# A sixteen-stage graph network on one Trainium2 core: degrees of the second group by TensorE, two loads on ScalarE's queue, four small last stores, new orders at both ends

## The chip, the cores and the metric

The kernel runs on one core of a Trainium2 chip. The metric is the device time of one execution in microseconds (us); the kernel before has a median of 603.62 us over 3 runs (603.27 to 603.69). The profile shows one execution of it. Its engines are named as the profile names them: PE (TensorE's matmuls), PEld (its weight loads), DVE (VectorE), ACT (ScalarE), POOL (GpSimd) and SP (SyncE, which here only issues DMAs).

## The reference

64 graphs of 128 nodes with 256 features each go through four layers, each followed by a residual and a layer norm. Cut to what is computed for one graph (`x` is 128x256, `adj` 128x128):

```python
x = norm(x + relu([x, adj @ x / max(deg, 1e-6)] @ W0.T))            # l0
h = norm(relu(Dn * (H @ (Be * (H.T @ (x @ W1.T)))) + b1))*gamma+beta # l1a
x = norm(x + x + Dn * (H @ (Be * (H.T @ (h @ W2.T)))) + b2)          # l1b, H = adj != 0
x = norm(x + adj @ (x @ W + b) / deg)                                # l2
x = norm(x + elu(softmax(where(adj > 0.5, leaky(x@Wa1 + (x@Wa2).T), -9e15), axis=1) @ (x @ W3)))  # l3
```

`deg` is the row sum of `adj`. The kernel multiplies the transposed adjacency by one over the degree, so it needs the inverse degrees of a graph as a row that is the same on all 128 partitions.

## The kernel before, in words

Nothing is looped over in the usual way. Each engine runs a list of small steps, one step for one graph `g`, and the steps of some eight graphs are in flight at once. A list has three parts: `fill()`, written out by hand for the first graphs; `step(s)`, the fixed order of the steady part (called for about 52 values of `s`, with a lag for each stage); and `drain()`, written out for the last graphs. An engine runs its list strictly in order; a step that waits on a semaphore holds all that stand behind it.

For one graph the steps are: `l0_project` and `l0_aggregate` (PE), `l0_residual` (DVE), the variance (ACT), the power to the minus a half and the scaled adjacency (POOL), then `conv1_aggregate`, `conv1_product`, `conv2_aggregate`, `conv2_product` for l1, `l2_aggregate`, `l2_product`, and `l3_sources`, `l3_aggregate`, `l3_product`, each with a rounding by ACT (`round_*`) and the remainder by DVE (`split_*`) ahead of the product. A product in float32 is made of three passes with rounded operands: high by high, high by low, low by high.

Graphs come in groups of four. SP loads a group's `adj` and `x` and stores a group's output, in one list with waits between. The inverse degrees of a group are 4 columns (`deg_inv`). Turning them into rows is done in two ways. For group 0, PE transposes each column, broadcast over 128 columns, into a PSUM bank (`first_degree_rows`, L438 to L447) and DVE multiplies the whole group in one instruction (`first_an`, L1228). For all others SP stores the 2 KB to memory and loads them back, broadcast over the partitions (`turn_degrees`, L349 to L356), and POOL multiplies graph by graph (`scale_adjacency`, L1948). SP's `turn_degrees(1)` stands ahead of the loads of group 2.

At the start there are also weights to prepare, woven into the fill lists: `w0` is loaded in two halves, rounded by ACT (L724) and split by DVE (L1148); `w1` is centred with column sums from PE (L414), rounded and split; for `w2`, DVE makes two weighted sums (`gamma_columns`, `beta_columns`, L1176), PE turns them into rows (`w2_constant_rows`, L419 to L425), DVE keeps and centres (`keep_rows`, L1203), ACT rounds (L788); for the last two layers the same with `layer_columns` (L1189), `layer_constant_rows` (L428), `keep_layer_rows` (L1212) and `round_wl`. One semaphore, `w2_rows_loaded`, counts the four loads of `w2`'s rows, gamma, beta and `b2`, and `gamma_columns` waits for all four.

Of the kernel before, what the change touches and what calls it, by code (L numbers as in the profile page):

```python
# [20 lines left out]
def build(nc, x, x_t, adj, adj_t, ident, w0_t, w1_t, b1, gamma_c, gamma, beta, w2_t, b2, w_l2, b_l2,  # L21
# [7 lines left out]
    with ExitStack() as ctx:  # L29
# [147 lines left out]
        w2_rows_loaded = sem("w2_rows_loaded")  # L177
        wl_loaded = sem("wl_loaded")
# [128 lines left out]
        def stage_from_group1(f, s, lag):  # L307

            if s - lag >= GROUP:
                stage(f, s, lag)  # L310
# [15 lines left out]
        def _(sp):  # L326
# [22 lines left out]
            def turn_degrees(n):  # L349

                i = n % 2
                sp.wait_ge(deg_inverted, n * GROUP + GROUP)
                sp.dma_start(degrees_dram[n], deg_inv[:, i]).then_inc(deg_stored, 16)
                sp.wait_ge(deg_stored, n * 16)
                sp.dma_start(deg_row[:, i], degrees_dram[n].partition_broadcast(P))\
                    .then_inc(deg_row_loaded[i], 16)  # L356
# [28 lines left out]
            turn_degrees(1)  # L385
# [6 lines left out]
            for n in range(G - 4, G):  # L392
                store(n)
            for i in range(2):
                sp.wait_ge(stored[i], G // 2 * 16 + 16)
# [3 lines left out]
        def _(pe):  # L399
# [28 lines left out]
            def layer_constant_rows():  # L428

                pe.wait_ge(wl_cols_made, 1)  # L430
                pe.wait_ge(an_ready, GROUP)
# [8 lines left out]
            def first_degree_rows():  # L440


                pe.wait_ge(ident_loaded, 16)
                pe.wait_ge(deg_inverted, GROUP)
                for j in range(GROUP):
                    mm = pe.transpose(bank_l3[:, j * P:(j + 1) * P],
                                      deg_inv[:, 0, j:j + 1].to_broadcast([P, P]), identity[:])  # L447
                mm.then_inc(degree_rows_made, 1)

# [114 lines left out]
            def fill():  # L564
                l0_project(0)
                first_degree_rows()
                w1_column_sums()
                adjacency(0)
                l0_aggregate(0)
                adjacency(1)  # L570
                adjacency(2)
                l0_project(1)
                adjacency(3)
                l0_aggregate(1)
                conv1_aggregate(0)
                l0_project(2)
                conv1_product(0)
                l0_aggregate(2)
                adjacency(4)
                w2_constant_rows()  # L580
                conv1_aggregate(1)
                adjacency(5)
                layer_constant_rows()
                adjacency(6)
                adjacency(7, -8)
                conv1_product(1)
                conv2_aggregate(0)
                l0_project(3)
                conv2_product(0)
                l0_aggregate(3)  # L590
                conv2_aggregate(1)
                conv1_aggregate(2)
                l0_project(4)
                conv1_product(2)
                l0_aggregate(4)
                l2_aggregate(0)
                conv2_product(1)
                l2_product(0)
                conv1_aggregate(3)
                l0_project(5)  # L600
                conv2_aggregate(2)
                conv1_product(3)
                l2_aggregate(1)
                l0_aggregate(5)
                l3_sources(0, 7)
                conv2_product(2)
                adjacency(8, -8)
                l2_product(1)
                adjacency(9, -9)
                conv1_aggregate(4)  # L610
                l0_project(6)
                adjacency(10, -10)
# [4 lines left out]
                l3_sources(1, 9)  # L617
                l0_aggregate(6)
                conv2_product(3)
                l3_product(0)  # L620
                l2_product(2)
                l0_project(7)
                l3_aggregate(1)
                conv1_aggregate(5)
                conv2_aggregate(4)
                l3_product(1)
                conv1_product(5)
                l3_sources(2, 8)
                l2_aggregate(3)
                l0_aggregate(7)  # L630
                conv2_product(4)
                l2_product(3)
                l0_project(8)
                conv1_aggregate(6)
                l3_aggregate(2)
                conv2_aggregate(5)
                conv1_product(6)
                l3_product(2)
                l3_sources(3, 7)
                l2_aggregate(4)  # L640
                l0_aggregate(8)
                conv2_product(5)
                l2_product(4)
                l0_project(9)
                conv1_aggregate(7)
                l3_aggregate(3)
                conv2_aggregate(6)
                conv1_product(7)
                l3_product(3)
                l3_sources(4)  # L650
# [3 lines left out]
                conv1_aggregate(8)  # L654
            def drain():
                l3_aggregate(56)
                l0_aggregate(61)
                conv2_aggregate(59)
                adjacency(63)
                l2_aggregate(58)  # L660
                conv1_product(60)
                conv2_product(59)
                l2_product(58)
                l3_sources(57)
                conv1_aggregate(61)
                l0_project(62)
                l3_product(56)
                l3_aggregate(57)
                l0_aggregate(62)
# [1530 lines left out]
```

## Time and profile before

| | before |
|---|---|
| median of 3 runs | 603.62 us |
| the profiled execution's own time | 602.01 us |
| its span, first to last instruction | 600.2 us |
| mean granted TensorE clock | 0.984 |
| busy: PE, PEld, DVE, ACT, POOL | 568.6, 519.1, 556.2, 486.8, 465.0 us |

The span is what the rows below are measured in, from its start at 0. Matmuls are pipelined: the start of one to the start of the next is the time that one takes from PE, and the duration shown for a single one is longer. The granted clock is a share of full speed: 1.00 is 2.4 GHz and 0.50 is 1.2 GHz.

### The profile page before, as it was taken

Reading aid. Unit: us, or ns where it says so; the run is one execution under the profiler, and the core shown is the slowest. Engines: PE = TensorE matmul, PEld = TensorE weight load, DVE = VectorE, ACT = ScalarE, POOL = GpSimd, SP = SyncE. Lnnn points to the kernel's source line nnn. Section 1 sums busy time; section 2 is a strip of 40 time slices with the busy share of each in tenths; the row PEclk is TensorE's granted clock in tenths of the full one; section 3 lists DMA queues with packets and bytes.
Section 4 is the critical chain, followed back from the end, with each engine's and each line's share of the span. In section 5 each row is a group of like instructions: output and inputs, shape, how many; then the busy total and the mean of one; then the engine's idle time right before and its main releaser. Section 6 shows DMA issues by size and latency. Waiting matters only on the chain.

```text
span 600.2 us, 16523 instructions
## 1 busy us (share of the span) xinstructions
PE 568.6 (95%) x3924; PEld 519.1 (86%) x3924; DVE 556.2 (93%) x2320; ACT 486.8 (81%) x1563; POOL 465.0 (77%) x832
## 2 busy tenths in 40 slices
PE   4779999999999999999999999999999999999973
PEld 3568898999999999999999999999999999998962
DVE  4799989999999999999999999999999999999993
ACT  3366778888888888888888888888888888888784
POOL 3358866888888888888888888988888888888641
PEclk9799999999999999999999999999999999999995
DMA  8723031220312223120312312031221313000000
GB/s 280 247 65 98 2 89 37 73 89 7 120 37 79 83 72 89 49 81 33 122 39 73 89 72 89 3 123 37 73 88 71 90 31 95 37 3 36 2 35 36
DMA packets 18670, 43.10 MB, mean 72 GB/s; under 512 B 4112, under 2 KB 4752, under 8 KB 18576
## 3 DMA queue, kind: packets, MB, share of 16 engines
q1 hardware_dynamic: 18576, 42.05, 21.4%
q8 instruction: 34, 0.56, 0.4%
q14 instruction: 60, 0.49, 0.3%
HBM read 33.62 MB, written 8.42 MB: 70 GB/s over the span
## 4 chain that ended last, share of the span: by engine, by line
PE 83%; issue 4%; POOL 3%; SPq 3%; DMA 2%; DVE 2%; ACT 2%; POOLq 0%; DVEq 0%; ACTq 0%
PE bank_sh L485 9%; PE bank_conv L462 9%; PE bank_l L462 9%; PE bank_l L463 9%; PE bank_l L465 9%; PE bank_conv L463 9%; PE bank_conv L465 9%; PE bank_agg L485 8%; PE bank_l L485 5%; PE bank_l L480 4%; PE bank_adj L455 2%; DMA degrees_dram<-deg_inv 2%; PE bank_adj L536 1%; DMA at_in<-in_adj_cols 1%; POOL rstd_l L1913 1%
## 5 line engine op out<-in xcount | busy, mean ns | idle before, releaser
L1913 POOL TENSOR_TENSOR rstd_l<-var_eps_l,minus_half 128x1 f32<-128x1 f32 x192 | 114.0, 594 | 41.2 <-ACT squares_l L841 40.8
L841 ACT ACTIVATE squares_l<-y,shift_l 128x256 f32<-128x256 f32 x128 | 64.6, 505 | 18.1 <-DVE shift_l L1136 17.7
L462 PE MATMUL bank_l<-wl_hi,ax_hi 128*128 128x256 f32 x256 | 71.1, 301 | 1.5 <-DVE ax_lo L1419 0.9
L485 PEld LDWEIGHTS bank_sh<-s_l1a,h 128*128 128x128 f32 x512 | 66.5, 191 | 6.4 <-POOL s_l1a L1918 3.4
L485 PE MATMUL bank_sh<-s_l1a,h 128*128 128x128 f32 x512 | 67.9, 276 | 2.8 <-POOL s_l1a L1918 2.8
L1913 POOL TENSOR_TENSOR rstd_l1a<-var_eps_l1a,minus_half 128x1 f32<-128x1 f32 x64 | 39.6, 619 | 34.4 <-ACT squares_l1a L841 32.9
L463 PE MATMUL bank_l<-wl_lo,ax_hi 128*128 128x256 f32 x256 | 65.6, 280 | 0.0
L462 PE MATMUL bank_conv<-w_hi,sh_hi 128*128 128x256 f32 x256 | 63.3, 283 | 0.0
L463 PE MATMUL bank_conv<-w_lo,sh_hi 128*128 128x256 f32 x256 | 61.7, 277 | 0.0
L462 PE MATMUL bank_l<-w_hi,xt_hi 128*128 128x512 f32 x128 | 52.0, 406 | 8.5 <-DVE w_lo L1148 7.2
L793 ACT ACTIVATE sh_hi<-bank_sh 128x512 fp32r<-128x512 f32 x64 | 38.2, 597 | 25.2 <-PE bank_sh L485 24.9
L841 ACT ACTIVATE squares_l1a<-h,shift_l1a 128x512 f32<-128x512 f32 x64 | 46.3, 723 | 15.2 <-DVE shift_l1a L1136 15.0
L1961 POOL TENSOR_SCALAR s_rhs<-h_t,edge_inv 128x128 f32<-128x128 f32 x64 | 39.9, 625 | 22.7 <-DVE edge_inv L1293 22.7
L1918 POOL TENSOR_SCALAR s_l<-adj_sb,rstd_l 128x128 f32<-128x128 f32 x64 | 52.0, 812 | 5.4
L462 PE MATMUL bank_conv<-w_hi,z_hi 128*128 128x512 f32 x128 | 56.1, 439 | 0.0
L1443 DVE CUSTOM_DVE_ANT_0 junk<-y,wa_row 128x256 f32<-128x256 f32 x128 | 54.1, 422 | 0.0
L463 PE MATMUL bank_l<-w_lo,xt_hi 128*128 128x512 f32 x128 | 51.7, 404 | 0.0
L463 PE MATMUL bank_conv<-w_lo,z_hi 128*128 128x512 f32 x128 | 51.2, 400 | 0.0
L462 PEld LDWEIGHTS bank_conv<-w_hi,sh_hi 128*128 128x128 f32 x256 | 48.1, 188 | 3.3 <-DVE sh_lo L1366 0.9
L462 PEld LDWEIGHTS bank_l<-wl_hi,ax_hi 128*128 128x128 f32 x256 | 48.5, 189 | 2.7 <-DVE ax_lo L1412 1.2
L465 PE MATMUL bank_l<-wl_hi,ax_lo 128*128 128x256 f32 x256 | 50.8, 280 | 0.0
L463 PEld LDWEIGHTS bank_conv<-w_lo,sh_hi 128*128 128x128 f32 x256 | 48.1, 188 | 2.6
(140 smaller groups left out, 2113.2 us busy)
## 6 DMA issues: line engine op xcount, KB each, us to landing
out_x<-out_st SPq DMA_DIRECT2D x16, 512.0 KB, 4.9
xt_in<-in_x_feats SPq DMA_DIRECT2D x15, 512.0 KB, 3.8
x_in<-in_x_nodes SPq DMA_DIRECT2D x15, 512.0 KB, 4.7
a_in<-in_adj_rows SPq DMA_DIRECT2D x16, 256.0 KB, 2.7
at_in<-in_adj_cols SPq DMA_DIRECT2D x16, 256.0 KB, 3.2
deg_row<-degrees_dram SPq DMA_DIRECT2D x15, 256.0 KB, 4.0
w_raw<-in_w_t SPq DMA_DIRECT2D x2, 256.0 KB, 3.4
w<-in_w_t SPq DMA_DIRECT2D x1, 512.0 KB, 6.3
```

What stands on the lines that cost most here:

```text
L455: pe.matmul(bank_adj[:, 0:P + 2], h_t[:, i, j], s_rhs[:, i, j], start=True, stop=True).then_inc(adj_done, 1)
L462: pe.matmul(psum, hi[c], w_hi[:, c], start=(c == 0), stop=False)
L463: pe.matmul(psum, hi[c], w_lo[:, c], start=False, stop=False)
L465: mm = pe.matmul(psum, lo[c], w_hi[:, c], start=False, stop=(c == n - 1))
L480: pe.matmul(bank_l0[:, 0:F], an_t[:, g // GROUP % 2, g % GROUP], pb_sb[:, g % 2], start=False, stop=True, skip_group_check=True).then_inc( ...
L485: mm = pe.matmul(chunk(psum, c), chunk(stationary, c), moving, start=True, stop=True)
L793: act.activation(sh_hi[:, g % 2], bank_sh[:], ACT.Copy).then_inc(sh_rounded, 1)
L841: act.activation(squares[n][:, r], Y[n][:, r], ACT.Square, scale=WIDTH[n] ** -0.5, bias=shift[n][:, r:r + 1], accum_out=var_eps[n][:, r:r ...
L1443: dve.tensor_tensor_reduce(junk[:, r, a], y2[:, r], wa_row[:, a], 1.0, 0.0, ALU.mult, ALU.add, wh_y2[:, r, a:a + 1]).then_inc(ready, 1)
L1913: pool.tensor_tensor(rstd[n][:, r:r + 1], var_eps[n][:, r:r + 1], minus_half[:], ALU.pow).then_inc(rstd_ready[n], 1)
L1918: pool.tensor_scalar(dst, matrix, rstd[n][:, g % 2:g % 2 + 1], None, ALU.mult)\
L1961: pool.tensor_scalar(s_rhs[:, i, j, 0:P], h_t[:, i, j], edge_inv[:, i, j:j + 1], None, ALU.mult).then_inc(s_rhs_ready, 1)
```

## The change

- `turn_degrees(1)` goes. `first_degree_rows` and `first_an` take a group number and run for groups 0 and 1 (PE writes group 1 into `bank_l2`); POOL's `scale_adjacency` begins with graph 8, and the counts that the waits look for are shifted by one group.
- The second half of `w0` and the identity are loaded by two DMAs that ACT issues ahead of its list; SP issues two fewer before the first adjacency.
- `beta_row` and `b2_row` get semaphores of their own: `gamma_columns` waits for `w2`'s rows and gamma only, `beta_columns` for beta besides, `keep_rows` for `b2`.
- The last group is stored in four DMAs of one graph each, and not in one of four.
- `fill()` and `drain()` of all four engines are redrawn: the same steps, some without those of group 1 on POOL, in another order. `step()` keeps its order. A function `keep_warm` is added and nothing calls it.

The core of the diff outside the lists:

```diff
-            for c in range(KT):
-                sp.dma_start(w0_raw[:, c], w0_t[:, c]).then_inc(w0_loaded[c], 16)
-            sp.dma_start(identity[:], ident).then_inc(ident_loaded, 16)
+            sp.dma_start(w0_raw[:, 0], w0_t[:, 0]).then_inc(w0_loaded[0], 16)
...
-            for dst, src in ((w2_rows[:], w2), (gamma_row[:], gamma.partition_broadcast(P)),
-                             (beta_row[:], beta.partition_broadcast(P)),
-                             (b2_row[:], b2.partition_broadcast(P))):
+            for dst, src in ((w2_rows[:], w2), (gamma_row[:], gamma.partition_broadcast(P))):
                 sp.dma_start(dst, src).then_inc(w2_rows_loaded, 16)
+            sp.dma_start(beta_row[:], beta.partition_broadcast(P)).then_inc(beta_loaded, 16)
+            sp.dma_start(b2_row[:], b2.partition_broadcast(P)).then_inc(b2_loaded, 16)
...
             load_x(1)
-            turn_degrees(1)
...
-            for n in range(G - 4, G):
+            for n in range(G - 4, G - 1):
                 store(n)
+            for j in range(GROUP):
+                sp.wait_ge(out_ready, GRAPHS - GROUP + j + 1)
+                sp.dma_start(out[G - 1][:, j], out_st[:, 1, j]).then_inc(stored[1], 16)
...
+            def first_degree_rows(n):
                 pe.wait_ge(ident_loaded, 16)
-                pe.wait_ge(deg_inverted, GROUP)
+                pe.wait_ge(deg_inverted, GROUP * (n + 1))
+                psum = (bank_l3, bank_l2)[n]
                 for j in range(GROUP):
+                    mm = pe.transpose(chunk(psum, j), deg_inv[:, n, j:j + 1].to_broadcast([P, P]),
+                                      identity[:])
...
+            act.dma_start(w0_raw[:, 1], w0_t[:, 1]).then_inc(w0_loaded[1], 16)
+            act.dma_start(identity[:], ident).then_inc(ident_loaded, 16)
             fill()
```

The new lists, as far as the prediction follows them, in the order of each engine:

```text
PE    l0_project(0) first_degree_rows(0) w1_column_sums l0_aggregate(0) adjacency(0) adjacency(1)
      l0_project(1) first_degree_rows(1) adjacency(2) l0_aggregate(1) adjacency(3) conv1_aggregate(0)
      w2_constant_rows l0_project(2) conv1_product(0) conv1_aggregate(1) l0_aggregate(2) adjacency(4..6)
      layer_constant_rows conv1_product(1) conv2_aggregate(0) l0_project(3) ... l2_product(0)
      conv2_aggregate(2) conv1_aggregate(3) l0_project(5) conv1_product(3) l2_aggregate(1)
      l0_aggregate(5) conv2_product(2) l2_product(1) l3_sources(0) conv1_aggregate(4) l0_project(6)
      conv2_aggregate(3) ...
PE    end: ... l0_aggregate(63) l3_aggregate(58) conv2_aggregate(61) conv1_product(62) l3_sources(59)
      l2_aggregate(60) l3_product(58) conv2_product(61) l2_product(60) conv1_aggregate(63)
      conv2_aggregate(62) conv1_product(63) l3_aggregate(59) ... conv2_product(63) l2_product(62)
      l3_aggregate(61) l2_aggregate(63) l3_product(61) l3_sources(62) l2_product(63) ...
DVE   ... first_an(0) centre_w1 degrees(4) l0_residual(0) ... split_w1 degree_inverse(4) ...
      count_edges(4) node_scale(1) first_an(1) node_rowsum(1) beta_columns gamma_columns node_clamp(3)
      l0_residual(1) split_z(0) ... keep_rows node_rowsum(3) conv1_bias(0) layer_columns means(0)
      beta_bias(0) split_z(1) ... split_w2 ... keep_layer_rows ... split_wl split_ax(0) ...
DVE   end: ... l1_residual(63) att_inv(61) means(63, l1b) ... l3_residual(61) means(61) l2_residual(63)
      att_inv(62) stats_of(63) attention(62) moments(63) src_weight(63) dst_weight(63) ...
POOL  ... split_xt(3) power(0, l0) scale_l0(0) ... add_eps(0) power(0, l2) scale_adjacency(8)
      scale_adjacency(9) scale_scores(0) split_xt(7) scale_edges(8) scale_edges(9) power(3, l1a)
      scale_edges(10) scale_l1a(3) ...
POOL  end: ... power(63, l1b) scale_l1b(63) add_eps(62, l2) ...
```

Before, DVE had `layer_columns` ahead of `conv1_bias(0)`, `gamma_columns` ahead of `l0_residual(1)` and `beta_columns` behind it, and `keep_rows` behind `conv1_bias(0)`; PE had `w2_constant_rows` behind `conv1_product(0)`; POOL had `scale_adjacency(8)` behind `scale_scores(1)`, and at the end `add_eps(62)` between `power(63, l1b)` and `scale_l1b(63)`; DVE had `l3_residual(61)` between `l2_residual(63)` and `stats_of(63)`.

## Rows read from the trace of the kernel before

**Rows 1.** Stretches of the span: length, busy time by engine, granted clock, DMA share, GB/s.
```profile
core 0: us, PE busy (x) PEld busy (x) DVE busy (x) ACT busy (x) POOL busy (x), PEclk, DMA share, GB/s
3.00:4.00 1.00, 0.00 (x0) 0.00 (x0) 0.00 (x0) 0.52 (x2) 0.33 (x1) 1.00 0.87 305
...
20.00:30.00 10.00, 8.86 (x34) 6.97 (x35) 8.01 (x33) 1.88 (x6) 4.85 (x8) 0.66 0.57 191
30.00:40.00 10.00, 6.72 (x42) 5.33 (x41) 9.19 (x26) 6.64 (x20) 5.71 (x10) 1.00 0.16 58
40.00:50.00 10.00, 9.07 (x60) 7.74 (x59) 10.00 (x36) 5.54 (x16) 5.66 (x9) 1.00 0.41 110
...
100.00:520.00 420.00, 420.00 (x2980) 389.63 (x2979) 407.42 (x1733) 363.83 (x1185) 356.22 (x636) 1.00 0.21 68
```
**Rows 2.** PE in order of time: start, us, instruction, [idle before, and its releaser].
```profile
7.21 0.76 PE L462 MATMUL bank_l<-w_hi,xt_hi 128*128 128x512 f32 x1 [7.21 <-DVE w_lo L1148]
...
9.90 1.06 PE L446 MATMUL bank_l<-identity,deg_inv 128*128 128x128 f32 x4
...
22.76 0.77 PE L462 MATMUL bank_l<-w_hi,xt_hi 128*128 128x512 f32 x1 [0.65 <-DVE y L1338]
...
31.81 0.50 PE L462 MATMUL bank_conv<-w_hi,z_hi 128*128 128x512 f32 x1
...
32.85 0.63 PE L465 MATMUL bank_conv<-w_hi,z_lo 128*128 128x512 f32 x2
```
**Rows 3.** DVE in order of time, the same columns.
```profile
11.05 0.69 DVE L1231 TENSOR_TENSOR an_t<-at_in,bank_l 128x512 f32<-128x512 f32 x1 [0.65 <-PE bank_l L446]
...
12.79 1.29 DVE L1154 SCALAR_TENSOR_TENSOR w<-bank_conv,w 128x512 f32<-128x512 f32 x2 [1.05 <-PE bank_conv L414]
...
20.96 0.69 DVE L1176 CUSTOM_DVE_ANT_0 out_st<-w_rows,gamma_row 128x512 f32<-128x512 f32 x1 [2.85 <-DMA b_row<-in_b]
...
24.79 0.43 DVE L1176 CUSTOM_DVE_ANT_0 junk<-wl,attn_row 128x256 f32<-128x256 f32 x1
...
28.24 0.75 DVE L1358 SCALAR_TENSOR_TENSOR u<-bank_conv,dn,b_row 128x512 f32<-128x512 f32 x1 [0.69 <-PE bank_conv L465]
...
29.87 1.40 DVE L1154 SCALAR_TENSOR_TENSOR w_g<-bank_sh,w_g 128x256 f32<-128x256 f32 x4
...
47.65 0.42 DVE L1412 TENSOR_TENSOR ax_lo<-bank_agg,ax_hi 128x256 fp32r<-128x256 f32 x1
```
**Rows 4.** SP's issues: start, us, line, transfer.
```profile
1.16 0.89 SPq L366 DMA_DIRECT2D w_raw<-in_w_t  x2
...
16.52 0.49 SPq L353 DMA_DIRECT2D degrees_dram<-deg_inv  x1
...
43.48 0.43 SPq L353 DMA_DIRECT2D degrees_dram<-deg_inv  x1
...
47.87 0.33 SPq L355 DMA_DIRECT2D deg_row<-degrees_dram  x1
```
**Rows 5.** Page, part 6: issues of one transfer, size, median us to landing.
```profile
deg_row<-degrees_dram SPq DMA_DIRECT2D x15, 256.0 KB, 4.0
```
**Rows 6.** POOL in order of time, columns as for PE.
```profile
31.15 0.52 POOL L1955 TENSOR_TENSOR an_t<-at_in,deg_row 128x128 f32<-128x128 f32 x1 [2.52 <-DMA deg_row<-degrees_dram]
...
34.41 1.08 POOL L1913 TENSOR_TENSOR rstd_l1a<-var_eps_l1a,minus_half 128x1 f32<-128x1 f32 x1 [0.41 <-ACT squares_l1a L841]
```
**Rows 7.** DVE, POOL and PE near the end, in order of time.
```profile
578.24 0.34 DVE L1471 TENSOR_SCALAR att_t<-p_att,inv_att,rstd_l 128x128 f32<-128x128 f32 x1
...
580.02 0.28 POOL L1906 TENSOR_TENSOR var_eps_l<-mean_var_l,eps_col 128x1 f32<-128x1 f32 x1
...
580.94 0.71 PE L485 MATMUL bank_agg<-an_l1b,y 128*128 128x128 f32 x4 [1.05 <-POOL an_l1b L1918]
...
584.22 0.41 DVE L1489 SCALAR_TENSOR_TENSOR y<-exp_h,elu_x 128x256 f32<-128x256 f32 x1
```
**Rows 8.** The stretch of the last store, columns as in the first group.
```profile
598.00:599.00 1.00, 0.00 (x0) 0.00 (x0) 0.00 (x0) 0.00 (x0) 0.00 (x0) 0.50 0.99 401
```

More of the change, by code:

```diff
@@ L1600, in fill @@
                 node_rowsum(5)
+                node_clamp(7)
+                degrees(8)
+                l0_residual(3)
+                degree_clamp(8)
+                split_sh(1)
+                degree_inverse(8)
+                conv1_bias(2)
+                incidence(8)
+                beta_bias(2)
                 means(3, "l0")
-                split_z(2)
+                means(2, "l1a")
+                base_sum(2)
+                raw_degree_inverse(8)
                 split_wl()
-                node_clamp(7)
@@ L1605, in fill @@
-                incidence(8)
+                split_ax(0)
+                l1_residual(1)
+                l0_residual(4)
+                means(1, "l1b")
+                l2_bias(0)
+                means(4, "l0")
+                l2_residual(0)
+                degree_ratio(4)
+                src_weight(0)
+                stats_of(0, "l2")
+                dst_weight(0)
+                moments(0, "l2")
+                split_z(3)
+                split_sh(2)
                 node_inverse(7)
-                l2_bias(0)
+                l2_bias(1)
@@ L1663, in fill @@
                 means(4, "l1a")
                 base_sum(4)
-                split_ax(2)
+                incidence(12)
+                l1_residual(3)
                 l0_residual(6)
+                means(3, "l1b")
+                l2_bias(2)
+                means(6, "l0")
+                elu_sum(0)
+                l2_residual(2)
                 masked(1)
-                l1_residual(3)
-                means(6, "l0")
-                means(3, "l1b")
+                src_weight(2)
+                l3_residual(0)
@@ L1683, in fill @@
+                beta_bias(5)
+                means(5, "l1a")
+                base_sum(5)
                 l2_bias(3)
-                split_sh(4)
+                l1_residual(4)
+                node_clamp(9)
+                means(4, "l1b")
+                l0_residual(7)
+                node_inverse(9)
+                count_edges(12)
+                node_scale(9)
+                edge_clamp(12)
+                means(7, "l0")
                 elu_sum(1)
+                masked(2)
                 l3_residual(1)
-                conv1_bias(5)
+                l2_residual(3)
@@ L1688, in fill @@
                 means(1, "l3")
[L1689 to L1698 removed]
+                src_weight(3)
+                split_z(6)
+                split_sh(5)
                 att_inv(2)
+                stats_of(3, "l2")
+                attention(2)
@@ L1711, in fill @@
+                base_sum(6)
+                att_inv(3)
+                l1_residual(5)
+                attention(3)
+                means(5, "l1b")
+                l0_residual(8)
                 elu_sum(2)
-                base_sum(6)
+                means(8, "l0")
                 l3_residual(2)
-                means(6, "l1a")
-                split_ax(4)
-                l0_residual(8)
+                l2_residual(4)
                 means(2, "l3")
-                masked(3)
-                l1_residual(5)
```

816 lines of the change are left out of this document (387 added, 429 removed).

## The prediction

> **What bounds the kernel now.** I read the stretches of the span first, then PE, DVE, POOL and SP in order of time at both ends. From 100 to 520 us PE is busy for 420.00 of 420.00 us and DVE for 407.42 [rows 1]: the steady part is bound by PE, DVE stands 3% behind, and `step()` keeps its order. The change can pay only at the ends, where PE rests. It pays by the time at which PE gets through the fill list, and by the length of the chain of the last graph.
>
> In the fill three things are to be seen. PE begins at 7.21, once both halves of `w0` are rounded and split [rows 2]. DVE then becomes the engine that never rests: 8.01, 9.19 and 10.00 us in the three stretches from 20 to 50 [rows 1], after one long wait of 2.85 us, put down to `b2`'s load, which the weighted sums for `w2` need only because of the shared semaphore [rows 3]. And from 20 to 30 PE's granted clock is 0.66 in the mean [rows 1], after a stretch in which PE had little to do: the two products that start at 22.76 end when DVE starts `conv1_bias(0)` at 28.24 [rows 2, 3], so a product of six matmuls takes 2.7 us at the level of 1.2 GHz, where one at 2.4 GHz takes 1.6 (31.81 to 33.4) [rows 2].
>
> **Part by part, the fill.** *Two loads on ACT's queue.* SP saves two issues of 0.45 us [rows 4], and both halves of `w0` are asked for at once. ACT pays two such issues ahead of its first table load; it waits for its first data anyway. The queues already carry 305 GB/s with a busy share of 0.87 at 3 to 4 us [rows 1], so the second half can't come without pushing something. `l0_project(0)` then starts between 6.3 (0.9 earlier) and 7.2; I take 0.4 earlier.
>
> The Trainium skill's page "DMA: Bandwidth & Descriptors" (Queues, rings and completion order) says that each DMA engine takes turns between the queue rows it has work for. By it the first half of `w0` and the first features would come later while the second half overtakes, and `l0_project(0)` would gain some 0.5 us and not 0.9; this is in the same bounds.
>
> *Group 1's degrees.* The store and load back take from 16.52 to 31.15, 14.6 us, at the end of which POOL has waited 2.52 us [rows 4, 6]. It goes, with four POOL instructions of about 0.52. But POOL then still waits 0.41 us for ACT before the next step [rows 6]: the trip was not what came last, and its end gains nothing by itself. In its place come four transposes, 1.06 us at the low clock [rows 2], hidden since DVE has `incidence`, `count_edges` and others to do behind `degree_inverse(4)`, and one DVE multiply of 0.69 [rows 3], which is on DVE's path. Without cover the transposes would cost DVE up to 1.06.
>
> *Sums for `w2`.* DVE works without a pause from 12.79 to the beginning of its wait, 20.96 - 2.85 = 18.11, that is 5.3 us [rows 3]. It now starts 0.4 earlier and has 0.69 more: 12.4 + 5.3 + 0.7 = 18.4. So the weighted sums start 2.55 us earlier than 20.96. All four (0.61 each, from the starts of such instructions) now stand ahead of `l0_residual(1)`, where two did: it moves from 22.2 to 18.4 + 2.5 + 0.1 = 21.0, ends at 21.4, and `l0_project(2)`, behind `w2_constant_rows` on PE, starts at about 21.8 instead of 22.76, a gain of 0.9.
>
> *What takes it back.* PE's pause from about 17 to 21 stays, so I let the clock fall as before: `l0_project(2)` and `conv1_product(0)` end at 27.3 instead of 28.2. DVE is done with `keep_rows` at about 24.4 and now waits, some 2.9 us, for `conv1_bias(0)`. Before, it filled this time with `layer_columns`, 24.79 to 28.24 - 0.69, 2.76 us [rows 3]; these now stand behind, on DVE's path. `keep_rows` goes the other way, 1.40 us of centring and 0.5 for two smaller instructions, 1.9 [rows 3].
>
> *The sum for the fill.* From `conv1_bias(0)` to the end of `split_ax(0)`, just ahead of `l2_product(0)`, DVE took 28.24 to 48.0, 19.8 us, of which 0.8 (30 to 40) and 0.3 (at 29) were waits [rows 1, 3]. Now it starts at 27.35 and has 2.76 - 1.9 = 0.9 more to do: 27.35 + 19.8 + 0.9 = 48.0 with the same waits, a gain of 0, and 46.9 with none, a gain of 1.1. The order is redrawn so that `round_w2`, the relus and variances no longer stand behind four waits for the adjacency on ACT, and PE has small stalls behind 48 that can go too; I take 1.0, with -1.0 and +4.0 as the ends (the clock gives the upper one, below).
>
> **The end.** *The last store.* 512 KB move at 401 GB/s [rows 8], 1.28 us. Of the four quarters three can leave earlier and the last needs 0.32: 0.96 less. Smaller rows in memory could cost some of it: 0.6 to 1.0, I take 0.95. SP has nothing queued behind.
>
> *The chain of graph 63.* PE waits 1.05 us at 580.94 for the scaled adjacency of `l2_aggregate(63)` [rows 7]. In this chain DVE had `attention(61)` ahead of `means(63)`, 0.26 net (0.34 less the overlap), and POOL had `add_eps(62)` of 0.28 ahead of the scaling [rows 7]; both move behind. That is 0.5 to 0.6. Later `l3_residual(61)` (584.22, 0.41, net 0.33) [rows 7] leaves the place between `l2_residual(63)` and its statistics. Together 0.9. On PE `l3_aggregate(58)` and `l3_product(58)`, at most 0.71 and 0.8 by rows of such matmuls [rows 2, 7], now stand ahead of `conv1_aggregate(63)`, but the same two of graphs 59 and 57 no longer stand between it and `conv1_product(63)`, so this product starts as before, within 0.3. I take 1.0 for the chain (0 to 1.5) and 2.0 for the end.
>
> **Sum.** 1.0 + 2.0 = 3.0 us less. The profiled execution's own time of 602.0 goes to 599.0; the median of the runs lies 1.6 us above it, so I forecast 603.6 - 3.0 = 600.6.
>
> **Rivals.** *The clock stays up.* In the new order PE has `first_degree_rows(1)` late in the pause, and less of a pause. If the clock stays at 2.4 GHz, the two products take 3.2 us from 21.8 and end at 25.0, 2.3 earlier than in my sum, and DVE's wait of 2.9 shrinks to 0.6: 598.3. Against it: the pause is still some 4 us with little in it.
>
> *DVE gives it all back.* The waits after 28 stay as they were, the fill gains 0, and only the end pays: 603.6 - 2.0 = 601.6. For it speaks that DVE is at 10.00 of 10 from 40 to 50 [rows 1], so nothing that is reordered there can be cheaper.
>
> *POOL stands on the trip of group 2: slower.* `scale_adjacency(8)` and `(9)`, which need the degrees that still go through memory, now stand ahead of `scale_scores(0)`, `split_xt(7)` and all else on POOL. The trip: stored at 43.48, loaded at 47.87, landing 4.0 later, 51.9 [rows 4, 5]; it hangs on `l0_residual(3)`, which moves little. Behind it POOL has eight more instructions of about 0.6 (0.52 and more [rows 6]) before `conv2_aggregate(3)` can run, to about 57; PE, by the products ahead of it (four of 1.6, two of 0.8 [rows 2], and the aggregates), gets there some 10 us after 47, at 57 too. So from a landing at 52 each us costs PE about one. With group 1's 14.6 us instead of 8.4 it lands 6 us later: 600.6 + 6 = 606.6. Against it: that trip went behind the weights, this one behind one group of `x`.
>
> *The change isn't what it says*, in that ACT's two issues hold up its table load: ACT's first rounding comes up to 0.9 late, and `l0_project(0)` gains nothing. DVE's path at 18.4 takes 0.4 of it: 601.0, inside my case.
>
> **Chances.** My case 0.52, its own range 599.2 to 602.0; the clock stays up 0.16; DVE gives it back 0.22; POOL on the trip 0.10. 0.2%, about what a measurement of this kernel can tell from no change, is 1.2 us, so faster is under 602.4. My case gives 0.49 to faster and 0.03 to the same; the clock 0.16 to faster; DVE 0.14, 0.06 and 0.02; POOL 0.01, 0.02 and 0.07. Sum: faster 0.80, same 0.11, slower 0.09. The range of 597.2 to 603.0 leaves out the better half of the clock's case and nearly all of POOL's.
>
> **What would show it.** DVE's first weighted sum at about 18.4 with no wait for a load; `l0_project(2)` at about 21.8; a granted clock near 0.5 from there to 27 and a DVE wait of 2 to 3 us ahead of `conv1_bias(0)`; `split_ax(0)` ending at about 47; no POOL wait on `deg_row` over 1 us near 51; PE's wait ahead of `l2_aggregate(63)` about half as long; the last transfer in a third of a us. I am wrong if DVE or POOL shows a new wait of over 2 us between 30 and 70, if the clock is at 1.00 throughout the fill, or if graph 63's `conv1_product` comes more than 1 us later against the end of the steady part.

## The result, and the profile after

The changed kernel takes 602.49 us in the median of nine runs (601.45 to 602.87), the kernel before 604.14 beside it (603.25 to 604.62): a ratio of 0.9969, 95% interval 0.9960 to 0.9978, that is 1.9 us less by the ratio (the two medians lie 1.65 apart). I had forecast 3.0 less. The gain is under two thirds of that: 602.49 lies inside the stated range of 597.2 to 603.0, but half a microsecond above the range that I gave my own case, 599.2 to 602.0. Of the three terms that make the gain up two are wrong, and one of them has the wrong sign.

Single executions of either kernel lie up to some 2 us from the median. The two that were profiled differ by 0.7 us the other way (602.0 before, 602.7 after), so below the traces serve to compare places, and the sizes come from ratios of many runs.

Stretches of the span of after (columns as in [rows 1]):

```profile
20.00:30.00 10.00, 7.31 (x30) 5.86 (x30) 8.07 (x35) 3.83 (x11) 5.07 (x8) 0.83 0.46 179
30.00:40.00 10.00, 8.41 (x50) 6.74 (x50) 8.97 (x28) 4.60 (x16) 5.18 (x8) 1.00 0.01 2
40.00:50.00 10.00, 9.26 (x59) 7.95 (x60) 9.69 (x35) 7.15 (x21) 6.56 (x11) 1.00 0.46 130
100.00:520.00 420.00, 419.87 (x2971) 389.42 (x2970) 405.17 (x1728) 363.29 (x1182) 359.88 (x635) 1.00 0.20 68
```

The granted clock from 20 to 30 is 0.83 where it was 0.66, and PE works more from 30 to 50. The steady part is as it was. The start in order of time, PE first, then DVE, SP and POOL of the changed kernel, here called after (start, us, instruction, [idle before, and its releaser]):

```profile
7.61 0.76 PE L471 MATMUL bank_l<-w_hi,xt_hi 128*128 128x512 f32 x1 [7.61 <-DVE w_lo L1160]
...
23.00 0.78 PE L471 MATMUL bank_l<-w_hi,xt_hi 128*128 128x512 f32 x1
...
25.70 0.42 PE L471 MATMUL bank_conv<-w_hi,z_hi 128*128 128x512 f32 x1
...
34.22 1.16 PE L494 MATMUL bank_sh<-s_l1a,h 128*128 128x128 f32 x8 [1.02 <-POOL s_l1a L1934]
```

```profile
19.56 0.71 DVE L1188 CUSTOM_DVE_ANT_0 out_st<-w_rows,beta_row 128x512 f32<-128x512 f32 x1
...
27.33 0.75 DVE L1373 SCALAR_TENSOR_TENSOR u<-bank_conv,dn,b_row 128x512 f32<-128x512 f32 x1 [1.93 <-PE bank_conv L474]
...
46.75 0.41 DVE L1427 TENSOR_TENSOR ax_lo<-bank_agg,ax_hi 128x256 fp32r<-128x256 f32 x1
```

```profile
46.89 0.33 SPq L357 DMA_DIRECT2D deg_row<-degrees_dram  x1
```

```profile
37.20 0.56 POOL L1929 TENSOR_TENSOR rstd_l<-var_eps_l,minus_half 128x1 f32<-128x1 f32 x1 [3.03 <-ACT squares_l L851]
...
52.09 1.00 POOL L1971 TENSOR_TENSOR an_t<-at_in,deg_row 128x128 f32<-128x128 f32 x2
```

`l0_project(0)` comes 0.40 us later than in [rows 2], not earlier. The weighted sums start at 19.56 with no wait for a load, 1.40 earlier than in [rows 3]. `l0_project(2)` starts at 23.00, 0.24 later than before and at the low rate. Then `conv1_product(0)` begins at 25.70 at the high rate (0.23 between matmuls), and DVE gets to `conv1_bias(0)` at 27.33. `split_ax(0)` comes 0.90 earlier than in [rows 3]. POOL takes group 2's degrees at 52.09 without a wait: the slower rival did not occur. But POOL has a new wait of 3.03 us, ending at 37.20, for the variance of graph 2 on ACT.

The end of after on PE, from a fixed place in the steady part (`conv2_aggregate(58)` at 533.21):

```profile
533.21 1.05 PE L494 MATMUL bank_sh<-s_l1a,h 128*128 128x128 f32 x8
...
550.17 0.50 PE L471 MATMUL bank_conv<-w_hi,z_hi 128*128 128x512 f32 x1 [0.69 <-DVE z_lo L1363]
...
566.91 1.16 PE L494 MATMUL bank_sh<-s_l1a,h 128*128 128x128 f32 x8 [0.59 <-POOL s_l1a L1934]
...
573.75 1.16 PE L494 MATMUL bank_sh<-s_l1a,h 128*128 128x128 f32 x8 [0.25 <-POOL s_l1a L1934]
...
580.59 0.71 PE L494 MATMUL bank_l<-att_t,y 128*128 128x128 f32 x4 [1.06 <-DVE att_t L1486]
...
581.75 0.93 PE L494 MATMUL bank_agg<-an_l1b,y 128*128 128x128 f32 x4 [0.45 <-POOL an_l1b L1934]
```

The wait ahead of `l2_aggregate(63)` fell from 1.05 [rows 7] to 0.45, as forecast. But PE has new waits ahead of it, on `conv1_product(61)` (0.69), `conv2_aggregate(62)` (0.59), `conv2_aggregate(63)` (0.25) and `l3_aggregate(61)` (1.06). `conv2_aggregate(63)` comes 40.54 us behind `conv2_aggregate(58)`. In the profiled execution of before that distance is 39.27, so graph 63 starts its second half 1.3 us late. Over this distance PE rests 1.54 us in after and 0.56 in before, and works 0.3 us more (39.00 against 38.71). The last store, answering to [rows 8]:

```profile
599.00:600.00 1.00, 0.00 (x0) 0.00 (x0) 0.00 (x0) 0.00 (x0) 0.00 (x0) 0.50 0.39 131
```

The last 128 KB take about four tenths of a microsecond; from ScalarE's last instruction to the end of the span it is 2.28 us, where before it was 3.07.

### The profile page after: what moved, and what is told of

It reads as the page before. It is cut to its first block, busy times and chain, and to the rows that moved or that the text cites. A ratio compares the mean times of both kernels' runs of the same rounds, so it can differ in the third digit from the quotient of the medians.

```text
span 600.9 us, 16529 instructions
## 1 busy us (share of the span) xinstructions
PE 571.9 (95%) x3928; PEld 521.3 (87%) x3928; DVE 556.5 (93%) x2321; ACT 487.8 (81%) x1563; POOL 468.9 (78%) x828
## 4 chain that ended last, share of the span: by engine, by line
PE 78%; POOL 7%; issue 6%; DVE 4%; ACT 2%; DMA 1%; POOLq 0%; DVEq 0%; SPq 0%; ACTq 0%
PE bank_l L471 9%; PE bank_l L472 9%; PE bank_l L474 9%; PE bank_conv L471 8%; PE bank_conv L472 8%; PE bank_conv L474 8%; PE bank_sh L494 8%; PE bank_agg L494 8%; PE bank_l L494 4%; PE bank_l L489 4%; PE bank_adj L464 2%; POOL rstd_l L1929 2%; PE bank_adj L545 1%; POOL rstd_l1a L1929 1%; POOL an_l1b L1934 1%
## 5 line engine op out<-in xcount | busy, mean ns | idle before, releaser
L1929 POOL TENSOR_TENSOR rstd_l<-var_eps_l,minus_half 128x1 f32<-128x1 f32 x192 | 116.2, 605 | 35.8 <-ACT squares_l L851 34.7
L471 PE MATMUL bank_l<-wl_hi,ax_hi 128*128 128x256 f32 x256 | 72.4, 305 | 2.2 <-DVE ax_lo L1434 1.8
L1929 POOL TENSOR_TENSOR rstd_l1a<-var_eps_l1a,minus_half 128x1 f32<-128x1 f32 x64 | 41.7, 652 | 32.5 <-ACT squares_l1a L851 30.1
L1934 POOL TENSOR_SCALAR s_l<-adj_sb,rstd_l 128x128 f32<-128x128 f32 x64 | 55.4, 865 | 5.7
L1984 POOL TENSOR_TENSOR xt_lo<-xt_in,xt_hi 128x256 fp32r<-128x256 f32 x64 | 47.5, 744 | 11.7 <-ACT xt_hi L768 11.7
L1373 DVE SCALAR_TENSOR_TENSOR u<-bank_conv,dn,b_row 128x512 f32<-128x512 f32 x64 | 47.3, 739 | 5.4 <-PE bank_conv L474 3.7
```

Source lines behind the costliest of these rows:

```text
L471: pe.matmul(psum, hi[c], w_hi[:, c], start=(c == 0), stop=False)
L1373: dve.scalar_tensor_tensor(out=u[:, r], in0=bank_conv1[:], scalar=dn[:, s:s + 1], in1=b1_row[:], op0=ALU.mult, op1=ALU.add)\
L1929: pool.tensor_tensor(rstd[n][:, r:r + 1], var_eps[n][:, r:r + 1], minus_half[:], ALU.pow).then_inc(rstd_ready[n], 1)
L1934: pool.tensor_scalar(dst, matrix, rstd[n][:, g % 2:g % 2 + 1], None, ALU.mult)\
L1984: pool.tensor_tensor(xt_lo[:, r], xt_in[:, g // GROUP % 2, g % GROUP], xt_hi[:, r].bitcast(F32), ALU.subtract).then_inc(xt_split, 1)
```

## The experiments

**Three parts, one at a time.** The change falls into a new start (fill orders of all engines, loads, group 1's degrees), a new end (drain orders of all engines) and a new store. Each was put alone into the kernel before, or taken out of the changed one. What is given as measured is the ratio to the kernel before, run beside it, with its 95% interval; the microseconds are worked out from the ratio.

*e1: the store alone.*

```diff
-            for n in range(G - 4, G):
+            for n in range(G - 4, G - 1):
                 store(n)
+            for j in range(GROUP):
+                sp.wait_ge(out_ready, GRAPHS - GROUP + j + 1)
+                sp.dma_start(out[G - 1][:, j], out_st[:, 1, j]).then_inc(stored[1], 16)
```

> The kernel before with one edit: the last group is stored graph by graph, all four orders as before. Theory A (the store works as priced, whatever stands ahead of it): the last transfer carries 128 KB instead of 512 KB; before's last stretch from the last ScalarE instruction to the span's end was 3.07 us, after's 2.28 us, so 0.8 us less, ratio 0.9987 (my prediction had 0.95 us). Theory B (the last transfer's fixed time swallows it, or the three earlier stores delay it): 0.2 us or less, ratio 0.9997 or more.

Measured: 0.9981 (0.9968 to 0.9994), 1.1 us less. This is theory A.

*e2: the start alone.* The changed kernel with the old `drain()` of PE, ACT, DVE and POOL and the old store.

> The changed kernel with the old orders of the end on all four engines and the old store of the whole last group: only the start is new. Theory A (the start is the main part of the gain; after entered the steady part 2.06 us earlier and had 0.83 us left at its end): 0.8 to 2.1 us less than before, ratio 0.9965 to 0.9987, and the conv2_aggregate near 104 us about 2 us earlier than before's 103.92. Theory B (my prediction's fill): 1.0 us less, 0.9983. Theory C (the lead is eaten by the steady part wholly, as the matmuls and VectorE are both nearly full there): within 0.3 us of before.

Measured: 0.9956 (0.9940 to 0.9971), 2.7 us less; the `conv2_aggregate` near 104 us came at 101.00. This is theory A or somewhat more, and B's 1.0 us is outside the interval.

*e3: the new end alone*, in the kernel before, with the old store.

> The kernel before with only the new orders of the end on all four engines, old start, old store. Theory A (the new end is slower: in the profiled executions it took 60.25 us from l3_aggregate(56), with the shorter store already in it, and before's 58.72): 1.5 to 2.4 us more than before, ratio 1.0025 to 1.004, with the granted clock at 0.50 from about 582 us as in after. Theory B (my prediction): 1.0 us less, 0.9983. Theory C (the end differs from execution to execution, the order makes nothing): within 0.3 us.

Measured: 1.0031 (1.0019 to 1.0044), 1.9 us more. PE of this run:

```profile
534.25 1.05 PE L485 MATMUL bank_sh<-s_l1a,h 128*128 128x128 f32 x8
...
551.23 0.50 PE L462 MATMUL bank_conv<-w_hi,z_hi 128*128 128x512 f32 x1 [0.69 <-DVE z_lo L1348]
...
568.05 1.16 PE L485 MATMUL bank_sh<-s_l1a,h 128*128 128x128 f32 x8 [0.53 <-POOL s_l1a L1918]
...
574.88 1.16 PE L485 MATMUL bank_sh<-s_l1a,h 128*128 128x128 f32 x8 [0.24 <-POOL s_l1a L1918]
```

The same waits as in after, and 40.63 us between the two aggregates. The four runs with the old end that were compared with it (before, e1, e2, e4) have 39.27, 39.31, 39.21 and 39.27. One point of theory A missed: the granted clock stayed at 1.00 until about 588 us here, no less long than with the old end (584 to 588), so the loss of 1.9 us is not the clock's. In after it fell at 582, and that one execution took a further 0.6 us at its end (21.05 us from `conv2_aggregate(63)` to the last matmul, against 20.43 in e3 and 20.0 to 20.2 with the old end).

*e4: new start and store, old end.*

> The changed kernel with only the old orders of the end on all four engines: new start, new store. Theory A (start and store give, the new end takes): 1.6 to 2.9 us less than before, ratio 0.9952 to 0.9973, that is as fast as the changed kernel or up to 1 us faster. Theory B (all three parts give, as predicted): 1.95 us less than before and 1.0 us slower than the changed kernel would be by the same sum (2.95 us less).

Measured: 600.09 us, 0.9940 (0.9923 to 0.9957), 3.6 us less. That is more than theory A had and against theory B, since the old end makes the kernel faster. The parts add: -2.7 - 1.1 = -3.8 against e4's -3.6, and with e3's +1.9 it is -1.9, the changed kernel. It had been slowed by its own end.

**What the start's gain is.** *e5: both halves of `w0` and the identity on SP again*, in e4.

```diff
-            sp.dma_start(w0_raw[:, 0], w0_t[:, 0]).then_inc(w0_loaded[0], 16)
+            for c in range(KT):
+                sp.dma_start(w0_raw[:, c], w0_t[:, c]).then_inc(w0_loaded[c], 16)
+            sp.dma_start(identity[:], ident).then_inc(ident_loaded, 16)
...
-            act.dma_start(w0_raw[:, 1], w0_t[:, 1]).then_inc(w0_loaded[1], 16)
-            act.dma_start(identity[:], ident).then_inc(ident_loaded, 16)
```

> The kernel of e4 (new start, new store, old end) with the second half of w0 and the identity back among SyncE's issues, as before the change; ScalarE issues nothing. Theory A (on two queues the first transfers share the engines and all land late: xt_hi began at 4.37 to 4.51 us in after, e2 and e4 and at 3.07 to 3.13 in before, e1 and e3; l0_project(0) at 7.59 to 7.68 against 6.36 to 7.21): l0_project(0) at 6.4 to 7.2, and the start with it: 0.5 to 1.0 us less than e4, ratio 0.9923 to 0.9932. Theory B (what follows l0_project(0) waits for the weighted sums and the loads behind them): l0_project(0) earlier but conv2_aggregate(0) where it was (33.15), and the time that of e4. Theory C (my prediction: SyncE's issues stand in a row, taking two away gains 0.9 us): 0.4 to 0.9 us more than e4.

Measured: 0.9949 (0.9935 to 0.9962), 0.5 us more than e4 by the ratios, with intervals that overlap. PE of e4, then of e5:

```profile
7.68 0.77 PE L471 MATMUL bank_l<-w_hi,xt_hi 128*128 128x512 f32 x1 [7.68 <-DVE w_lo L1160]
...
10.92 1.88 PE L416 MATMUL bank_conv<-w,ones_col 128*128 128x512 f32 x4
...
13.92 0.46 PE L464 MATMUL bank_adj<-s_rhs,h_t 128*128 128x130 f32 x2 [0.46 <-ACT adj_sb L759]
```

```profile
6.38 0.77 PE L473 MATMUL bank_l<-w_hi,xt_hi 128*128 128x512 f32 x1 [6.38 <-DVE w_lo L1160]
...
10.56 2.85 PE L418 MATMUL bank_conv<-w,ones_col 128*128 128x512 f32 x4
...
14.53 0.46 PE L466 MATMUL bank_adj<-s_rhs,h_t 128*128 128x130 f32 x2 [0.46 <-POOL s_rhs L1977]
```

Theory A is outside the interval; the time alone does not tell B from C. `l0_project(0)` comes 1.3 us earlier, so the second queue does make the first data late, and C's reason, that SP's row of issues holds it up, is out. But the column sums of `w1` start only 0.4 earlier and take 2.85 us instead of 1.88: the first two of their four records take 0.99 and 0.84 us from start to start, the others 0.43, as all do in e4. (The granted clock of these stretches reads 1.00, so it does not show this low rate.) The second adjacency product is then 0.6 later than in e4. That need not come from the load: in the seven runs that have e4's start without dummies in it this product lies between 13.92 and 15.30. So nothing is seen to hang on this load, and half a microsecond either way stays possible.

The clock differs too. In the three runs with the old start (before, e1, e3) the granted clock is at 0.50 for 6.8 us between 18 and 28 us; in the eight runs that have the new start without the dummy matmuls tried below, for 3.4 us. In e3 it fell once more, from 35.6 to 39.0. The stretches of e1 (old start), and of e4:

```profile
19.00:20.00 1.00, 0.68 (x2) 0.28 (x2) 1.00 (x1) 0.00 (x0) 1.00 (x2) 0.86 1.01 373
20.00:21.00 1.00, 0.00 (x0) 0.00 (x0) 1.00 (x7) 0.00 (x0) 1.00 (x1) 0.50 1.10 409
...
25.00:26.00 1.00, 1.00 (x3) 0.72 (x3) 1.00 (x4) 0.35 (x1) 1.00 (x2) 0.50 0.07 21
26.00:27.00 1.00, 1.00 (x5) 0.80 (x4) 0.39 (x1) 0.00 (x0) 1.00 (x3) 0.73 0.00 0
```

```profile
20.00:21.00 1.00, 0.40 (x2) 0.40 (x3) 1.00 (x5) 0.00 (x0) 0.55 (x1) 0.91 1.05 404
21.00:22.00 1.00, 1.00 (x6) 0.83 (x5) 0.88 (x5) 0.32 (x1) 0.00 (x0) 0.50 1.06 420
...
24.00:25.00 1.00, 1.00 (x5) 0.77 (x5) 0.96 (x4) 0.15 (x1) 1.00 (x3) 0.88 0.42 160
```

Only `l0_project(2)` falls into it now; before, `conv1_product(0)` did too. That this gains time is not shown. `conv1_bias(0)`, which waits for that product, starts at 28.24, 27.16 and 26.28 us in the three runs with the old start, and between 26.25 and 28.04 in the eight with the new one.

Executions of one and the same start thus differ by 2 us here, and with them the row on which the prediction's third part rests. DVE's wait of 2.85 us ahead of the weighted sums [rows 3] belongs to one execution. With the same start it is 1.21 in e1, and in e3 there is none (e1, then e3):

```profile
18.99 1.09 DVE L1179 CUSTOM_DVE_ANT_0 out_st<-w_rows,gamma_row 128x512 f32<-128x512 f32 x1 [1.21 <-DMA b_row<-in_b]
...
18.20 0.69 DVE L1176 CUSTOM_DVE_ANT_0 out_st<-w_rows,gamma_row 128x512 f32<-128x512 f32 x1
```

Two distances do not scatter so. From `conv1_bias(0)` to `l2_product(0)` it is 20.17, 20.17 and, in e3 with its second fall of the clock, 21.81 us with the old start, and 19.88 to 19.90 with the new one. From there to the `conv2_aggregate` near 104 us it is 55.51 to 55.61 against 54.22 to 54.77. Together that is 1.0 to 1.7 us, e3's second fall left out. The rest of the 2.7 is not to be seen in the traces; the profiled executions of before, e1 and e3 were 1.0 to 1.6 us faster than the medians of their runs, so their starts may not be the usual ones. Which piece of the new start (degrees, sums, orders) gives what was not taken apart.

What is left of the low stretch can be tested by filling PE's pauses.

*e7 and e10: dummies in the start.* Both are e4 with dummy matmuls in two pauses, 14 and 7 in e7, 6 and 3 in e10 (e10 shown). They are the calls of `keep_warm`, which the changed kernel defines and never calls, with the bank as a second argument.

```diff
+                keep_warm(6, bank_agg)
                 conv1_aggregate(0)
+                keep_warm(3, bank_sh)
                 w2_constant_rows()
```

> The kernel of e4 with dummy 128x128 matmuls in two pauses of the start: 14 ahead of conv1_aggregate(0) (a wait of 1.71 us in e4, 1.14 in after), 7 ahead of w2_constant_rows (0.83). In after the granted clock is 0.50 from 23.0 to 25.7 us, and l0_project(2) takes 2.7 us there against 1.63 for l0_project(1) at 1.00. Theory A (the clock stays up and the next rows follow): l0_project(2) 1.1 us shorter, conv1_product(0) earlier, VectorE's wait of 1.93 us ahead of conv1_bias(0) shorter: 0.8 to 1.2 us less than e4. Theory B (the rival of the prediction only shifts: VectorE sets the start, and conv2_aggregate(0) waits for POOL all the same): l0_project(2) shorter, conv2_aggregate(0) within 0.3 us of 33.15, time that of e4. Theory C (dummies in the way): 0.3 to 1.0 us more.

Measured: 0.9970 (0.9959 to 0.9981), 1.8 us slower than e4. PE of e7:

```profile
19.34 3.29 PE L456 MATMUL bank_agg<-ones_col 128*128 128x128 f32 x28
...
22.91 1.73 PE L456 MATMUL bank_sh<-ones_col 128*128 128x128 f32 x14
```

This is theory C, and a larger loss than it had: the clock stayed at 1.00 in the start, but 14 dummies are 28 records of 0.11 us, twice as long as I had reckoned, and stand in the way.

> As e7, with fewer dummies: 6 and 3 instead of 14 and 7, as each turned out to be two matmuls of 0.11 us (28 records for 14), so that e7's ran 1.6 and 0.9 us beyond the waits. Theory A (the granted clock stays at 1.00, l0_project(2) takes 1.6 us instead of 2.6, and the start follows): conv2_aggregate(0) 0.7 to 1.2 us earlier against the second adjacency product than e4's 19.23 us (e7: 20.28 with the dummies in the way), ratio 0.992 to 0.993. Theory B (VectorE or POOL sets the start): 19.1 to 19.5 us, ratio as e4's 0.994. Theory C (nine dummies are too few, the clock falls): as e4, with 0.50 at 21 to 24 us.

Measured: 0.9931 (0.9916 to 0.9947). From the second adjacency product to `conv2_aggregate(0)` it is 33.70 - 15.41 = 18.29 us instead of e4's 19.23 (19.23 to 19.65 in the eight runs without these dummies), the clock is at 1.00 from 18 to 28 us, and `l0_project(2)` takes 1.47 us (23.57 to 25.04). In place this is theory A; in time the interval overlaps e4's, so the half microsecond is not shown.

**What the new end costs.** *e8: graph 58's last part put off*, in the changed kernel.

```diff
-                elu_sum(58)
-                l3_residual(58)
-                means(58, "l3")
...
                 base_sum(63)
+                elu_sum(58)
+                l3_residual(58)
+                means(58, "l3")
```

> The changed kernel, its new end kept, with layer 3's last part of graph 58 moved behind the first half of graph 63, as the old order has it: elu_sum(58), l3_residual(58), means(58) on VectorE behind base_sum(63), variance, shift_l3 and norm_l3 of 58 with scale_x3(60) on ScalarE behind the l1a variance of 63, power(58, l3) on POOL behind scale_l1a(63), l3_product(59) on TensorE behind conv2_aggregate(63). Theory A (the new end is late because VectorE, busy 95% there, finishes graphs 57 and 58 ahead of graph 63's conv1_bias: 0.42 + 0.51 + 0.3 = 1.2 us for one graph, and TensorE waits): conv2_aggregate(63) about 1 us earlier against conv2_aggregate(58) than after's 40.54 us (before: 39.27), 0.7 to 1.2 us less than the changed kernel, ratio 0.995 to 0.9958. Theory B (it is the clock that falls at 582 us, or the order of TensorE): within 0.3 us of the changed kernel's ratio 0.9969.

Measured: 1.0059 (1.0045 to 1.0073), 5.4 us slower than the changed kernel by the ratios. Both theories missed. `conv2_aggregate(63)` stayed 40.55 us behind `conv2_aggregate(58)`, and a new wait appeared:

```profile
576.58 0.71 PE L494 MATMUL bank_l<-att_t,y 128*128 128x128 f32 x4 [2.31 <-DVE att_t L1486]
```

So this piece by itself is not what makes graph 63 late. Layer 3's last parts hang on one another (`scale_x3(60)` needs `elu_sum(58)`, so it had to move too); that putting one off made graphs 59 to 61 late fits the new wait but was not tested.

*e9: the other way round*, graph 57's last part as early as in the new end, in e4.

```diff
                 conv2_aggregate(60)
+                l3_product(57)
...
                 conv1_aggregate(63)
-                l3_product(57)
```

> The kernel of e4 (new start, new store, old end) with one piece of the new end: layer 3's last part of graph 57 is done as early as the new order does it (l3_product(57) behind conv2_aggregate(60) on TensorE instead of behind conv1_aggregate(63), exp_elu(57), elu_sum(57), l3_residual(57), means(57), its variance, shift_l3, norm_l3 and power moved accordingly). Theory A (the new end costs because finished graphs are served ahead of the last ones: 0.75 us of TensorE, 1.2 us of VectorE stand ahead of graphs 61 to 63): conv2_aggregate(63) 0.5 to 1.2 us later against conv2_aggregate(58) than e4's 39.27 us, ratio 0.995 to 0.996 where e4 had 0.994. Theory B (the piece lies in slack, the loss has another place, as the run with graph 58 put off suggests): conv2_aggregate(63) within 0.2 us, ratio as e4's.

Measured: 0.9999 (0.9988 to 1.0010), 3.6 us slower than e4 by the ratios.

```profile
532.94 1.05 PE L494 MATMUL bank_sh<-s_l1a,h 128*128 128x128 f32 x8
...
560.59 0.32 PE L545 MATMUL bank_adj<-identity,wh 128*128 128x128 f32 x1 [1.02 <-POOL wh L1961]
...
563.65 0.71 PE L494 MATMUL bank_agg<-an_l1b,y 128*128 128x128 f32 x4 [0.45 <-POOL an_l1b L1934]
...
567.43 0.68 PE L494 MATMUL bank_l<-att_t,y 128*128 128x128 f32 x4 [0.56 <-DVE y L1444]
...
574.80 1.16 PE L494 MATMUL bank_sh<-s_l1a,h 128*128 128x128 f32 x8
```

This is theory A, and stronger: `conv2_aggregate(63)` is 41.86 us behind `conv2_aggregate(58)`, 2.6 more than in e4. Serving a finished graph early puts POOL and DVE work ahead of graphs 60 to 63, and PE waits for them. The orders of the new end do the same: ahead of graph 63's `conv1_bias` DVE has done layer 3's last part of graphs 56, 57 and 58, where the old order has done 56 and 57. That the new end's loss has this cause is argued from e9, not shown, and which of its moves costs what stays open: its waits are not the same as e9's, e8 took back the piece of graph 58 and graph 63 stayed as late, and the order of one engine alone was not exchanged.

**The clock at the end.** *e6 and e11: dummies in the pauses of the end*, in e4; 8, 2, 13, 8, 9, 9 in e6, and 4, 1, 6, 3, 3, 4 in e11.

```diff
+                keep_warm(4, bank_conv1)
                 l2_aggregate(63)
...
+                keep_warm(6, bank_conv1)
                 l3_aggregate(62)
```

> The kernel of e4 with dummy 128x128 matmuls into a bank that is no longer used, placed in TensorE's pauses of the end (8, 2, 13, 8, 9, 9 of them ahead of l2_aggregate(63), l2_product(63), l3_aggregate(62), l3_sources(63), l3_aggregate(63), l3_product(63)), sized by the waits seen there (1.05, 0.29, 1.56, 0.97, 0.85, 0.93 us) at 0.11 us each. In e4 the granted clock is 0.50 from 584 us on. Theory A (the clock falls because TensorE pauses; at 1.00 l3_aggregate(63), l3_product(63) and what stands between would take 1.2 to 1.6 us less): ratio 0.9915 to 0.9925. Theory B (the clock falls anyway, or matmuls are not what the end waits for): within 0.4 us of e4's 600.09. Theory C (dummies run over the end of the wait and delay the real ones): 0.3 to 1.0 us more than e4.

Measured: 0.9984 (0.9973 to 0.9994), 2.7 us slower than e4; the clock is at 1.00 to the last matmul, but 21.89 us from `conv2_aggregate(63)` to there instead of 20.15. This is theory C, again larger than it had, by the same error as in e7.

> As e6, with fewer dummies: 4, 1, 6, 3, 3, 4 instead of 8, 2, 13, 8, 9, 9, each two matmuls of 0.11 us, so that none outlasts the wait it stands in; in e6 they outlasted them by 6.3 us in sum and conv2_aggregate(63) to the last matmul took 21.89 us instead of e4's 20.15. Theory A (the clock stays up, the last matmuls run at twice the rate, nothing stands in the way): 18.6 to 19.3 us there, ratio 0.9915 to 0.993. Theory B (the clock falls none the less): 0.50 from 584 us, 20.15 us, ratio as e4's. Theory C (the end is bound by ScalarE, VectorE and POOL between the matmuls): clock up, yet within 0.3 us of 20.15.

Measured: 598.30 us, 0.9918 (0.9904 to 0.9932).

```profile
571.46 1.16 PE L494 MATMUL bank_sh<-s_l1a,h 128*128 128x128 f32 x8
...
581.71 1.50 PE L456 MATMUL bank_conv<-ones_col 128*128 128x128 f32 x12
...
589.32 0.39 PE L471 MATMUL bank_l<-wl_hi,ax_hi 128*128 128x256 f32 x1
...
589.90 0.40 PE L474 MATMUL bank_l<-wl_hi,ax_lo 128*128 128x256 f32 x2
```

The same distance is now 590.30 - 571.46 = 18.84 us, 1.3 less, as theory A has it. The ratios differ by 1.3 us too, but their intervals touch (0.9904 to 0.9932, e4's 0.9923 to 0.9957), so in time the gain is likely rather than certain. The Trainium skill's page "TensorE: Matmul & The Clock Gate" (What's actually happening) says that the rate follows how busy the engine has lately been; the trace agrees, with the clock at 1.00 to the last matmul where e4 had 0.50 from 584 on.

*e12: both sets of dummies.*

> The kernel of e4 with the dummies of e10 and those of e11: new start, new store, old end, the clock held in both stretches. Theory A (the two clock losses are separate and add): e11's 0.9918 and a further 0.9 to 1.1 us of the start, ratio 0.990 to 0.991; conv2_aggregate(0) 18.2 to 18.5 us behind the second adjacency product, 18.8 to 18.9 us from conv2_aggregate(63) to the last matmul. Theory B (the start's gain is eaten in the steady part, where TensorE and VectorE are both nearly full: in e10 0.9 us at conv2_aggregate(0) left 0.5 us of the time): ratio 0.991 to 0.992.

Measured: 596.83 us (596.47 to 598.21), 0.9912 (0.9898 to 0.9927), 5.3 us less than before, the lowest median of all. The distances are 18.27 us in the start and 18.81 in the end, as theory A has it; whether the start's gain is worth anything beyond e11's, the intervals don't tell.

## Why the prediction was right and where it was wrong

That the time came out inside the stated range is luck in good part, because two misses offset each other: I had 1.0 (start) + 0.95 (store) + 1.0 (chain of graph 63) less; the runs show 2.7 + 1.1 less and 1.9 more.

- *Two loads on ACT's queue: wrong, with no gain shown.* I took 0.4 us earlier for `l0_project(0)`; it came 0.4 to 1.4 later than in the runs with the old start (6.36 to 7.21 there, 7.58 to 7.72 with the new one). ACT's first rounding of the features began at 4.47 instead of 3.10. The rule of the Trainium skill's page "DMA: Bandwidth & Descriptors" (Queues, rings and completion order), that each DMA engine takes turns between the queue rows, agrees in direction; the features landed later by more than I had made of it. In e5 nothing was seen to hang on it.
- *Group 1's degrees: right.* The multiply takes 0.67 and the transposes 0.62; POOL's wait of 2.52 for the degrees is gone. POOL rests no less for it: its waits between 28 and 70 us sum to 10.5 us before and 10.6 after, and the one of 3.03 at 37.20 is new at its place. A new wait of over 2 us on POOL there was one of my own marks for being wrong, and it came; that it cost anything is not shown.
- *Sums for `w2`: right on the wait, wrong on the gain.* There is no wait for a load, and all four stand ahead of `l0_residual(1)`; but they start at 19.56, not 18.4, and `l0_project(2)` at 23.00, not 21.8. I took the 2.85 us of one execution for the kernel's. Over the runs without dummies in the start the sums begin at 18.20 to 20.96 with the old start and 18.85 to 20.24 with the new one, `l0_project(2)` at 21.43 to 22.76 and 22.28 to 23.42: the 0.9 is not there.
- *"I let the clock fall as before": wrong.* It fell, but came back at 25.7 and not near 28. That made up the 1.2 us that `l0_project(2)` was late: `conv1_bias(0)` at 27.33 against my 27.35 is two errors that cancel, at a place that scatters by 2 us. DVE's wait ahead of it was 1.93, not 2.9.
- *The sum for the start: right at its place by luck, too small in all.* Ahead of `l2_product(0)` after leads by 1.19 (47.22 against 48.41), e4 by 1.18 over e1; I had 1.0. But 0.91 of either lead is there at `conv1_bias(0)` already, where executions of one start differ by more. And I stopped there. Between 48 and 104 us PE waits once for 1.0 us and once for 0.8 in each of the three runs with the old start, and in after and e4 never over 0.55: after leads by 2.06 at 104. This is the term that was mis-sized, 2.7 us (1.8 to 3.6) instead of 1.0; I named these stalls and gave them no number.
- *The store: right.* 0.95 forecast, 1.1 (0.4 to 1.9) by the runs, 0.8 by the rows.
- *The chain of graph 63: wrong.* The wait of [rows 7] halved as I said. The step that failed is "so this product starts as before, within 0.3". `conv1_product(63)` starts 34.6 us behind `conv2_aggregate(58)` instead of 33.3, 1.3 later, which was my own mark for being wrong. I had compared the matmuls that stand ahead of it on PE, and not what DVE and POOL have to do before they release PE.
- *Rivals.* POOL did not stand on group 2's trip. DVE did not give the start back. The clock's rival was half true: it stayed up for half of the stretch that I had let it fall for. Where dummies held it up throughout (e10), `conv2_aggregate(0)` came 0.9 earlier against its reference point, and not by the rival's 2.3.

## What to carry to other kernels

When an order is redrawn at several places, measure them apart: a part that costs 1.9 us hid in a change that gained 1.9. At the end of a pipelined kernel, follow the last item through every engine that releases the bound one; work on finished items put ahead of it can cost more than its own length, as in e9. Before a wait in the start is priced, look for it in other executions: the 2.85 us of one were 1.21 and nothing in two more. Pauses of TensorE at the end could be filled with dummy matmuls that keep its clock up, shorter than the waits they stand in; those that ran longer (e6, e7) cost time.

## What the runs showed of the hardware

- The granted clock stood at 0.50 for 6.8 us between 18 and 28 us in the three runs with the old start, and for 3.4 us in the eight with the new one and no dummies there.
- PE's pauses at the end of e4 are 1.6 us at most, and the clock fell all the same at 584 us; with 21 dummy matmuls of 0.22 us in these pauses (e11) it stayed at 1.00 to the last matmul.
- The first matmuls of all runs come at half the later rate (512 columns every 0.43 us in `l0_project(0)` of e5, every 0.23 in `conv1_product(0)` of after), while the granted clock of their stretches reads 1.00.
- One `matmul` call on plain 32-bit operands of 128x128 is two records of 0.11 us at the level of 2.4 GHz.
